# Mean and variance of whole rows by VectorE's aggregation instruction in a fused attention and FFN kernel

**Profile.** How to read it: one execution, slowest core, us unless ns; L and a number is a source line. 1 busy time by engine, 2 the same in 40 slices (tenths; PEclk the granted TensorE clock), 3 DMA queues, 4 the chain that set the end, 5 groups by cost and what they waited for, 6 DMA issues and landing times. The chain is left out here.

```text
span 1008.9 us, 18469 instructions
## 1 busy us (share of the span) xinstructions
PE 909.3 (90%) x6503; PEld 707.5 (70%) x6503; DVE 852.0 (84%) x1270; ACT 624.6 (62%) x1058; POOL 720.0 (71%) x539
## 2 busy tenths in 40 slices
PE   3636628999999999999999999999999999999996
PEld 3424418777777777877777777777787777777773
DVE  6898898899999999999999999999999999353132
ACT  2745826867586767766686758676776665452431
POOL 3656656787779886997789876987699788542332
PEclk9866958999999999999999999999999999999998
DMA  6011050014102320114002310232011301120001
GB/s 179 0 43 42 1 125 1 1 42 114 34 2 64 84 64 0 33 48 111 16 0 62 98 48 0 62 83 62 1 25 53 76 17 63 54 52 2 22 1 42
DMA packets 78319, 46.14 MB, mean 46 GB/s; under 512 B 39608, under 2 KB 72376, under 8 KB 78264
## 3 DMA queue, kind: packets, MB, share of 16 engines
q1 hardware_dynamic: 73400, 45.10, 16.9%
q10 hardware_dynamic: 4864, 0.32, 0.3%
HBM read 28.63 MB, written 16.78 MB: 45 GB/s over the span
## 5 line engine op out<-in xcount | busy, mean ns | idle before, releaser
L1118 DVE TENSOR_TENSOR prod<-ps_x,qkvl 128x2048 f32<-128x2048 f32 x128 | 290.8, 2280 | 10.4 <-ACT ps_x L786 6.5
L650 PE MATMUL ps_gate<-xhi,wg 128*128 128x256 f16 x1024 | 230.6, 273 | 2.3 <-DVE xlo L1229 1.7
L650 PE MATMUL ps_gate<-xlo,wg 128*128 128x256 f16 x1024 | 230.5, 273 | 0.0
L650 PE MATMUL ps_up<-xhi,wu 128*128 128x256 f16 x1024 | 230.5, 273 | 0.0
L650 PE MATMUL ps_up<-xlo,wu 128*128 128x256 f16 x1024 | 230.5, 273 | 0.0
L856 ACT ACTIVATE gact<-ps_gate,sgate 128x256 f32<-128x256 f32 x256 | 106.6, 467 | 157.0 <-PE ps_gate L650 155.4
L1012 POOL TENSOR_TENSOR flo<-fuse,fhi 128x512 f16<-128x512 f32 x128 | 148.4, 1162 | 72.4 <-ACT fhi L862 72.3
L952 POOL TENSOR_TENSOR sum<-prod 128x1024 f32<-128x1024 f32 x64 | 150.6, 2364 | 39.9 <-DVE prod L1118 36.9
L1238 DVE SCALAR_TENSOR_TENSOR fuse<-ps_up,sup,gact 128x256 f32<-128x256 f32 x256 | 110.3, 472 | 75.8 <-PE ps_up L650 63.9
L961 POOL TENSOR_TENSOR sum<-prod 128x1024 f32<-128x1024 f32 x64 | 151.5, 2369 | 19.5 <-DVE prod L1118 12.8
L670 PE MATMUL ps_acc<-wd,flo 128*128 128x512 f16 x512 | 153.3, 379 | 0.0
(11 more groups left out here) (155 smaller groups left out, 1411.4 us busy)
## 6 DMA issues: line engine op xcount, KB each, us to landing
xb<-in_L_attn_x SPq DMA_DIRECT2D x64, 128.0 KB, 2.7
xr<-in_L_attn_x SPq DMA_DIRECT2D x16, 512.0 KB
attn_rows<-ratt SPq DMA_DIRECT2D x16, 512.0 KB, 3.5
o<-attn_rows SPq DMA_DIRECT2D x32, 256.0 KB, 4.2
out_x<-y SPq DMA_DIRECT2D x15, 512.0 KB
x<-in_L_ffn_w_gate SPq DMA_DIRECT2D x1, 1024.0 KB, 5.4
xr<-in_L_ffn_w_up SPq DMA_DIRECT2D x1, 1024.0 KB, 8.2
out_x<-y SPq DMA_DIRECT2D x2, 256.0 KB
```

Of the source, the lines that this page charges most:

```text
L650: mm = nc.tensor.matmul(ps[:, HALF * i:HALF * i + HALF], w[:, k, P * j:P * j + P], xs[:, k, rows], start=(k == 0 and part == 0), stop=(k = ...
L1118: nc.vector.tensor_tensor(prod[:, half].rearrange("p (s j k) -> p s j k", j=WIN, k=WIN), left[:, :, None, :].broadcast_to([P, 4 * WIN, WIN ...
```

**Timings so far.**

| | before |
|---|---|
| median of 3 runs | 1010.31 us (1009.2 to 1011.27) |
| the profiled execution | 1010.6 us, span 1008.9 us |
| TensorE (PE) matmuls busy | 909.3 us, 90% of the span |
| VectorE (DVE) busy | 852.0 us, 84% |
| GpSimd (POOL) busy | 720.0 us, 71% |
| ScalarE (ACT) busy | 624.6 us, 62% |

**Task.**

```python
def _layernorm(x, axis=-1, eps=1e-05):
    m = jnp.mean(x, axis=axis, keepdims=True)
    v = jnp.var(x, axis=axis, keepdims=True)
    return (x - m) / jnp.sqrt(v + eps)

def _L0_ffn_ref(x, w_gate, w_up, w_down, s_gate, s_up, s_down):
    gate = jax.nn.silu(_qmatmul(x, w_gate, s_gate))    # 512 -> 2048, int8 weights
    up = _qmatmul(x, w_up, s_up)
    return _qmatmul(gate * up, w_down, s_down)         # 2048 -> 512

# x is (4, 1024, 512) float32
x = x + _layernorm(_L0_attn_ref(_layernorm(x), ...))   # attention over windows of 8 tokens of 16 channels
x = x + _layernorm(_L0_ffn_ref(_layernorm(x), ...))
```

**Change tried.** In the three row norms `mean_var` is replaced by `moments`: one `bn_aggr` for each row block (128x6 in, 128x2 out: mean and variance), behind one small `tensor_scalar` that reads the last statistics into a spare column. The six VectorE operations become 1 + 4, 1 + 2 or 1 + 1. Their factors (-1, and 2^-20 on the variance of norm 2) are gone from VectorE: GpSimd's new `row_std` multiplies the mean by -1 or -1024 and, for norm 2 only, 1/std by 1024. So GpSimd has four operations in place of three, or five for norm 2. Two constants more are set in the setup. The order of all steps is unchanged.

```diff
--- before.py
+++ after.py
@@ -78,7 +78,10 @@
         lnb = sb("lnb", [P, C])
         neghalf = sb("neghalf", [P, WIN])
         eps1 = sb("eps1", [P, WIN])
-        epsx = sb("epsx", [P, NQ])
+        negone = sb("negone", [P, NQ])
+        negx = sb("negx", [P, NQ])
+        xscale = sb("xscale", [P, NQ])
+        spare = sb("spare", [P, 1])
         epsc = sb("epsc", [P, 1])
         sgate = sb("sgate", [P, MB])
         sup = sb("sup", [P, MB])
@@ -923,6 +926,19 @@
                 pool.wait_ge(ln1_read, t + 1)
                 inv_std(ln1[:, 2, :], ln1[:, 3, :], ln1[:, 0, :], ln1[:, 1, :], eps1, ln1_pool, 2 * t, ln1_rs)
 
+            def row_std(rs, nb, mean, var, chain, base, done, scale=None):
+
+                n = rs.shape[1]
+                nc.gpsimd.tensor_tensor(nb, mean, (negx if scale else negone)[:, 0:n], ALU.mult).then_inc(chain, 1)
+                nc.gpsimd.tensor_tensor(rs, var, eps1[:, 0:n], ALU.add).then_inc(chain, 1)
+                pool.wait_ge(chain, base + 2)
+                nc.gpsimd.tensor_tensor(rs, rs, neghalf[:, 0:n], ALU.pow).then_inc(chain, 1)
+                pool.wait_ge(chain, base + 3)
+                a = nc.gpsimd.tensor_tensor(nb, nb, rs, ALU.mult)
+                if scale:
+                    a = nc.gpsimd.tensor_tensor(rs, rs, scale[:, 0:n], ALU.mult)
+                a.then_inc(done, 1)
+
             def token_bias(at, bank):
                 t, g = at
                 pool.wait_ge(xn_done, WIN * t + WIN)
@@ -982,23 +998,23 @@
             def ffn_norm1(t, bank):
                 pool.wait_ge(f_stats, 2 * t + 1)
                 need(pool, x1_done, t)
-                inv_std(frs[:, 0, 0, :], frs[:, 0, 1, :], fmv[:, 0, :, 1], fmv[:, 0, :, 0], eps1, f_pool, 4 * t, f_rs)
+                row_std(frs[:, 0, 0, :], frs[:, 0, 1, :], fmv[:, 0, :, 0], fmv[:, 0, :, 1], f_pool, 6 * t, f_rs)
 
             def ffn_norm2(t, bank):
                 pool.wait_ge(f_stats, 2 * t + 2)
-                inv_std(frs[:, 1, 0, :], frs[:, 1, 1, :], fmv[:, 1, :, 1], fmv[:, 1, :, 0], epsx, f_pool, 4 * t + 2,
-                        f_rs)
+                row_std(frs[:, 1, 0, :], frs[:, 1, 1, :], fmv[:, 1, :, 0], fmv[:, 1, :, 1], f_pool, 6 * t + 3,
+                        f_rs, xscale)
 
             def finish(t, hi, bank):
                 pool.wait_ge(y_stats, 2 * t + hi + 1)
-                inv_std(frs[:, 2, 0, 0:2], frs[:, 2, 1, 0:2], fmv[:, 2, 0:2, 1], fmv[:, 2, 0:2, 0], eps1, y_pool,
-                        2 * (2 * t + hi), y_rs)
+                row_std(frs[:, 2, 0, 0:2], frs[:, 2, 1, 0:2], fmv[:, 2, 0:2, 0], fmv[:, 2, 0:2, 1], y_pool,
+                        3 * (2 * t + hi), y_rs)
 
             def finish_last(t, u, bank):
                 one = slice(u, u + 1)
                 pool.wait_ge(y_stats, 2 * t + 1 + u + 1)
-                inv_std(frs[:, 2, 0, one], frs[:, 2, 1, one], fmv[:, 2, one, 1], fmv[:, 2, one, 0], eps1, y_pool,
-                        2 * (2 * t + 1 + u), y_rs)
+                row_std(frs[:, 2, 0, one], frs[:, 2, 1, one], fmv[:, 2, one, 0], fmv[:, 2, one, 1], y_pool,
+                        3 * (2 * t + 1 + u), y_rs)
 
             def finish_add(t, hi, bank):
                 pool.wait_ge(x1_done, t + 1)
@@ -1015,9 +1031,9 @@
 
             for const, value in ((ident, 0.0), (pair, 0.0), (spread, 0.0), (spread0, 0.0), (marks, 0.0),
                                  (tokens[:, 0], 0.0), (tokens[:, 1], 1.0), (neghalf, -0.5), (eps1, EPS),
-                                 (epsx, EPS * XSCALE ** -2), (epsc, EPS * C), (evenly, 2.0 ** -5)):
+                                 (negone, -1.0), (negx, -XSCALE), (xscale, XSCALE), (epsc, EPS * C), (evenly, 2.0 ** -5)):
                 nc.gpsimd.memset(const[:], value).then_inc(pool_zero, 1)
-            pool.wait_ge(pool_zero, 12)
+            pool.wait_ge(pool_zero, 14)
 
 
             nc.gpsimd.affine_select(out=ident[:], in_=ident[:], compare_op=ALU.not_equal, fill=1.0, base=0,
@@ -1036,7 +1052,7 @@
             tokens1 = tokens[:, 1]
             nc.gpsimd.affine_select(out=tokens1, in_=tokens1, compare_op=ALU.is_ge, fill=0.0, base=C,
                                     pattern=[[-C, WIN + 2]], channel_multiplier=1).then_inc(pool_zero, 1)
-            pool.wait_ge(pool_zero, 13)
+            pool.wait_ge(pool_zero, 15)
             nc.gpsimd.affine_select(out=tokens1, in_=tokens1, compare_op=ALU.is_ge, fill=0.0, base=-1,
                                     pattern=[[C, WIN + 2]], channel_multiplier=-1).then_inc(tokens_done, 1)
             pair3 = pair[:].rearrange("p (r e) -> p r e", e=2)
@@ -1192,11 +1208,19 @@
                     dve.wait_ge(xl_done, 4 * n + 4)
                     add_token(nc.vector, g)
 
-            def row_stats(src, i, st, chain, base, done, scale=1.0, blocks=slice(0, NQ)):
-                for q in range(blocks.start, blocks.stop):
+            def moments(i, rows, st, chain, n, done):
+
+                dve.wait_ge(chain, n)
+                nc.vector.tensor_scalar(spare[:], st[:, rows[0], 1:2], 0.5, None, ALU.mult)
+                for q in rows:
+                    a = nc.vector.bn_aggr(fmv[:, i, q, :], st[:, q, :])
+                a.then_inc(done, 1)
+
+            def row_stats(src, i, rows, st, chain, n, done):
+                for q in rows:
                     a = nc.vector.bn_stats(st[:, q, :], src[:, q, :])
                 a.then_inc(chain, 1)
-                mean_var(st[:, blocks], W, fmv[:, i, blocks, 0], fmv[:, i, blocks, 1], chain, base, done, -1.0, scale)
+                moments(i, rows, st, chain, n, done)
 
             def ffn_norm1(t, bank):
                 for hi in range(2):
@@ -1205,7 +1229,7 @@
                     for q in (2 * hi, 2 * hi + 1):
                         a = nc.vector.bn_stats(fst[:, q, :], o1[:, q, :])
                 a.then_inc(f_chain, 1)
-                mean_var(fst, W, fmv[:, 0, :, 0], fmv[:, 0, :, 1], f_chain, 6 * t, f_stats, -1.0)
+                moments(0, range(NQ), fst, f_chain, 2 * t + 1, f_stats)
 
             def norm1_add(t, bank):
 
@@ -1221,7 +1245,7 @@
 
             def ffn_norm2(t, bank):
                 dve.wait_ge(xr_sum, NQ * t + NQ)
-                row_stats(xr, 1, fst, f_chain, 6 * t + 3, f_stats, XSCALE ** -2)
+                row_stats(xr, 1, range(NQ), fst, f_chain, 2 * t + 2, f_stats)
 
             def fx(t, hi, u, bank):
                 dve.wait_ge(xhi_done, 4 * t + 2 * hi + u + 1)
@@ -1245,7 +1269,7 @@
                 dve.wait_ge(last_down, u + 1)
                 nc.vector.tensor_tensor(y[:, u, :], ps_acc[u][:], sdown[:], ALU.mult).then_inc(acc_read, 1)
                 dve.wait_ge(acc_read, NQ * t + 2 + u + 1)
-                row_stats(y, 2, yst, y_chain, 3 * (2 * t + 1 + u), y_stats, blocks=slice(u, u + 1))
+                row_stats(y, 2, (u,), yst, y_chain, 2 * t + 2 + u, y_stats)
 
             def finish_add_last(t, u, bank):
 
@@ -1259,7 +1283,7 @@
                 for q in range(2):
                     nc.vector.tensor_tensor(y[:, q, :], ps_acc[q][:], sdown[:], ALU.mult).then_inc(acc_read, 1)
                 dve.wait_ge(acc_read, NQ * t + 2 * hi + 2)
-                row_stats(y, 2, yst, y_chain, 3 * (2 * t + hi), y_stats, blocks=slice(0, 2))
+                row_stats(y, 2, range(2), yst, y_chain, 2 * t + hi + 1, y_stats)
 
             nc.vector.memset(ones[:], 1.0).then_inc(wvt_done, 1)
             steps = [0]
```

**After the run.** The kernel needs nearly the same time, 0.26% less.

The changed kernel took 1007.8 us (median of 9 runs, 1006.54 to 1008.23) against 1010.31 us; the ratio of the fast runs is 0.9974 with a 95% interval of 0.9965 to 0.9984. One of nine runs of the kernel before, at 1032.64 us, was a slow one and does not count in it. So the kernel is faster by about 0.26%, clear of the measurement's noise, where no change above 0.2% was forecast; the time stands on the lower end of the stated range (1007.8 us). The span of the profiled execution went from 1008.9 to 1006.4 us.

The account below looks back on a forecast made before the run. The prediction took TensorE to bound the kernel from 162 to 907 us; 0.5 us from tile 0 and 0.3 us at the end made 0.8 us, so 1009.6 us, no change above 0.2% (chance 0.78), likely range 1007.8 to 1011.6 us.

Parts of the forecast that it names:

- TensorE bounds the stretch from 162 to 907 us: From 162 to 907 us matmuls keep TensorE busy 741.7 of 745 us; saved VectorE time buys back at most 3.3 us.
- These idle pieces mostly wait for other things than a row norm: TensorE's 3.3 us of idle time was said to wait mostly for other work, so only norms with nothing beside them count.
- Aggregations cost about as much as the small operations: Norm statistics on four blocks: one small operation and four aggregations take about 0.5 us against 0.79 us, 0.3 us saved.
- The tail gives 0.3 us: End of the kernel: 0.75 us of small operations on one block become about 0.3 us, GpSimd adds 0.1 to 0.2 us.
- Tile 0 gives 0.5 us: Both norms before tile 0's first FFN matmul: 0.3 us from the second, 0.2 us from the first, GpSimd's addition taken off.
- The strongest way to the other side: Aggregations at 0.5 us each add over 1.2 us per norm, TensorE waits, 1014 us; chance of slower 0.10.
- The sum is 0.8 us: Whole kernel: tile 0's 0.5 us and the end's 0.3 us together, giving a forecast of 1009.6 us.
- The rival explanation: VectorE's total busy time counts, so every norm pays its share: 1009.8 us with the one place alone, 1008.3 us everywhere else.

**Why the prediction was wrong.**

The cause of the gain: one of the four row norms of a tile, that of the FFN output's second half, stood on a path that ended at TensorE. VectorE starts it when TensorE's down matmuls end, then makes `cent` (in the attention's own layernorm of the tile that follows), for which GpSimd waits; VectorE waits for GpSimd once more, and GpSimd for VectorE's next product `prod`, both are busy in between, and the path ends at GpSimd's addition of the attention, for which TensorE's transposes waited 0.4 us in each of the loop's four tiles. The new statistics free VectorE 0.46 us earlier, and the four waits are gone: TensorE reaches the end of tile 4's transposes 2.1 us earlier. With the change made in this one place alone the kernel took 1008.43 us; with it made everywhere else it took 1009.21 us and TensorE's four waits were back; the kernel before took 1010.3 us. From the attention transposes in tile 0 to those in tile 5 the traces of the two have 546.57 and 548.18 us, the kernel before 548.28 us and the kernel after 546.15 us. What the other norms save turns into a longer wait of VectorE for TensorE ahead of that one norm.

- **TensorE bounds the stretch from 162 to 907 us, so only its idle time can be bought back, at most 3.3 us.** Right, and the gain of 2.1 us stayed inside it.
- **These idle pieces mostly wait for other things than a row norm.** This is the step that failed. The releaser of the four pieces, 1.7 us in all, is indeed no norm but GpSimd's attention addition, 32 us behind the norm. The table of waits names only the last link. Followed back, each wait on the way is for work that was itself late: GpSimd for VectorE's `prod`, VectorE for GpSimd's `flo` (the low half of the FFN's f16 split), GpSimd for VectorE's `cent`, and VectorE had run without a pause from the down matmuls through the norm to `cent`. There was no slack on the way, so the norm's 0.46 us arrived whole. Four times 0.5 us was left out of the sum.
- **Aggregations cost about as much as the small operations, so 0.3 us are saved on four blocks.** Nearly right for four, though the six operations do not all start 0.08 us apart as was said (the five gaps are 0.08, 0.07, 0.20, 0.08 and 0.19 us). From the first small operation to the next piece of work 0.71 us before (143.78 to 144.49) and 0.36 us after (144.03 to 144.39): 0.35 us saved. For two blocks the saving is larger, 0.49 us (0.71 to 0.22), as six operations on two blocks took as long as on four, while the aggregations go by block. The estimate for four was silently used for all.
- **The tail gives 0.3 us.** It gave 0.4: VectorE's part shrank by 0.5 us (0.83 to 0.33 us up to GpSimd's first operation), and GpSimd's grew by 0.1 us (1.51 to 1.62 us up to ScalarE's start).
- **Tile 0 gives 0.5 us.** The matmuls that keep TensorE warm did start earlier: 11.13 us after the first norm's `bn_stats` in place of 11.68 us, 0.55 us better. But they then ran 6.52 us in place of 6.23 us, and 0.26 us are left: from those `bn_stats` to the first FFN matmul it is 20.19 us in place of 20.44. In the profiled execution the setup ahead had taken 0.26 us longer, so the first FFN matmul stands at 161.72 and 161.73 us. What goes with the longer run is the granted clock, which rose at nearly the same time. The two timelines, before and then after:

```profile
159.02 1.04 PE L640 MATMUL ps_w<-ident,o 128*128 128x128 f32 x8
```

```profile
152.67 6.52 PE L727 MATMUL ps_acc<-ident 128*128 128x128 f32 x32 [10.87 <-DVE fmv L1216]
159.03 1.04 PE L643 MATMUL ps_w<-ident,o 128*128 128x128 f32 x8
```

  The stretch up to 157.9 us before, and after (granted clock last but two):

```profile
150.00:157.90 7.90, 4.94 (x23) 4.94 (x24) 7.80 (x13) 3.32 (x5) 4.68 (x6) 0.50 0.00 0
```

```profile
150.00:157.90 7.90, 5.23 (x24) 5.23 (x25) 7.87 (x12) 3.30 (x5) 4.97 (x8) 0.50 0.00 0
```

  Both run at 0.50, the 1.2 GHz level, and the next 4 us at 0.99 and 0.95. So starting earlier bought more matmuls at half the clock. The other traces go the same way: where tile 0 had the old statistics these matmuls ran 6.16 and 6.23 us, where it had the new ones 6.32 to 6.53 us, and from those `bn_stats` to the first FFN matmul it is 20.38 and 20.44 us against 20.00 to 20.20 us, 0.2 to 0.4 us better. The Trainium skill, in "TensorE: Matmul & The Clock Gate", Part 1, says that the array's clock is halved by default, that activity lifts this, and that the number of matmuls run at the low clock differs between runs. The traces agree: 5.23 us of busy time at 0.50 in place of 4.94 us before nearly the same rise.
- **The strongest way to the other side, an aggregation with a large fixed cost.** It did not come: two aggregations take 0.24 us together and four 0.37 us.
- **The sum is 0.8 us and the time 1009.6 us.** Taken from 1010.31 us it is 1009.5 us. The two terms came to about 0.7 us, tile 0 less and the tail more than forecast, so what is missing is the four waits. The measured time stands on the lower end of the range, but no term of the prediction leads there.

The rival explanation, that VectorE's load as a whole counted, is refuted. VectorE's busy time fell by 8.5 us between 230 and 907 us with the one place left as before, and the waits stayed. Adding 1 us of VectorE work to the finish of the second half cost 4.9 us, as tiles 1 to 5 each passed it on. The same work in the finish of the first half cost 0.3 us by the medians, within noise, and 0.7 us between the transposes of tile 0 and tile 5 in the trace: VectorE had waits in which it was absorbed, and still waited 0.26 to 0.82 us for TensorE before the second half's finish in tiles 1 to 5 (0.52 to 0.64 us without the delay).

The Trainium skill, in "Perfetto Trace Analysis", section "Optimization Strategy", advises finding the gaps on the engine to be sped up and what blocks each. The trace agrees that the gaps hold the gain, 2.1 us of them. In this kernel what blocked the gap was itself late by work that lies 32 us earlier.

**What to carry to other kernels.**

When the bounding engine is 99.6% busy, the rest is a short list of waits, and a change in a loop is multiplied by the number of tiles; so follow each repeated wait back through the engine named, past all work without idle time, and at each wait for another engine go on with that engine, until you come to a start that the bounding engine itself has released. Whatever lies between is on the path, even if it computes something else for another tile. What is saved ahead of that start only makes the wait there longer. A delay of 1 us put first in one step and then in another shows directly which has slack.

**What was not expected of the hardware.**

The six small operations on VectorE take 0.71 us whether they work on four or on two columns, and 0.67 us on one, always up to the start of the next work. A wait and one small operation with aggregations behind it take 0.36 us for four blocks, 0.22 us for two and 0.16 us for one. GpSimd's power operation depends on the size instead: 1.02 us on 128x4, 0.71 us on 128x2 and 0.56 us on 128x1. Sixteen independent small operations on one column started 0.06 us apart on VectorE.
